# Masking the diagonal blocks of the geometric exponents on VectorE instead of GpSimd

### What does this kernel compute?

```python
scores = jnp.where(causal, q @ k^T * scale, -inf); attn = softmax(scores); out = attn @ v
qp = einsum('bhtd,hd->bht', q[..., :3], head_dirs)
kp = einsum('bhtd,hd->bht', k[..., :3], head_dirs)
geo = qp[..., :, None] * kp[..., None, :]
geo = jnp.where(causal, geo, -inf)
geo_out = softmax(geo, axis=-1) @ v
out = out + head_scales * stop_gradient(geo_out - out)
```

### What was edited?

The buffer `diagonal`, GpSimd's two steps that fill it and its affine_select are removed. VectorE's scalar_tensor_tensor now covers the diagonal block too, so that a diagonal step has 512, 384, 256 or 128 columns (before: 384, 256, 128 or none). In those steps it then takes the minimum of the diagonal block and a 128x128 float32 mask `later` (0 where the key may be seen, -1e30 elsewhere), after a wait on its own semaphore. The mask is loaded in the setup. The exponents of allowed pairs are at most 0, as the row `geo[1]` holds the negated extremum, so that the minimum with 0 keeps them. The semaphores between the engines are counted anew, and GpSimd's and SyncE's turns are reordered in places: the row maxima of part 1 are fetched after the pieces of later weights are stored, and the normalising of the last head is ahead of a store of maxima.

```diff
@@ sync: geo_load @@
-                sp.wait_ge(q["geo_ready"], (b - 1) * ROW_STEPS + row_steps(last_of_group[g]) + START)
-                sp.wait_ge(q["diagonal_made"], 4 * ((b - 1) * NG + g) + 4 + START)
+                sp.wait_ge(q["geo_ready"], (b - 1) * NB + last_of_group[g] + 1 + START)
@@ sync: turn @@
                     send(b - 1, NG - 1, (s - 1) % SETS)
-                maxima_in(b, 1)
-                if before:
                     sums_load(b - 1)
                     send_parts(b - 1)
                 if more:
                     geo_load(b + 1, 0)
+                maxima_in(b, 1)
@@ gpsimd @@
-            def make_diagonal(b, g, half):
...
-                blocks, first = diagonal[:, half, :, :], g * GT + 2 * half
-                rows = [geo[:, r, first * P:(first + 2) * P].rearrange("p (t n) -> p t n", t=2) for r in range(2)]
-                keys = kp_t[:, first:first + 2, ds(b, 1)].rearrange("p t o -> p (t o)").unsqueeze(2).to_broadcast([P, 2, P])
-                pool.tensor_tensor(blocks, rows[1], keys, ALU.add).then_inc(q["diagonal_made"], 1)
-                pool.wait_ge(q["diagonal_made"], 2 * n + 1 + START)
-                pool.tensor_tensor(blocks, blocks, rows[0], ALU.mult).then_inc(q["diagonal_made"], 1)
...
-            def send_diagonal(b, g, x):
...
-                pool.affine_select(geo_x[:, i % GSLOTS, off:off + P], diagonal[:, x // 2, x % 2, :], [[1, P]], ALU.is_ge, below,
-                                   base=0, channel_multiplier=-1).then_inc(q["diagonal_out"], 1)
...
             def turn(b, s, k, before, more):
-                for x in range(GT):
-                    send_diagonal(b, 0, x)
                 maxima_out(b, 1)
-                for half in range(2):
-                    make_diagonal(b, 1, half)
                 if more:
...
                     fetch_piece(b)
                 maxima_out(b, 2)
...
+                if before:
+                    normalise(b - 1, (s - 1) % SETS)
                 if more:
                     maxima_out(b + 1, 0)
...
@@ scalar: turn @@
-                    act.wait_ge(q["geo_ready"], b * ROW_STEPS + row_steps(s) + START)
-                    if j >= GT * g:
-                        act.wait_ge(q["diagonal_out"], b * NT + j + 1 + START)
+                    act.wait_ge(q["geo_ready"], b * NB + s + 1 + START)
@@ vector: exponents @@
                 g, j = B_STEPS[i]
-                off = max(0, j - GT * g + 1) * P
-                if off == GTOK:
-                    return
+                off = max(0, j - GT * g) * P
...
-                dve.scalar_tensor_tensor(out[:, off:GTOK], geo[:, 1, at], kp_t[:, j, ds(b, 1)].rearrange("p o -> p o"),
-                                         geo[:, 0, at], ALU.add, ALU.mult).then_inc(q["geo_ready"], 1)
+                ins = dve.scalar_tensor_tensor(out[:, off:GTOK], geo[:, 1, at], kp_t[:, j, ds(b, 1)].rearrange("p o -> p o"),
+                                               geo[:, 0, at], ALU.add, ALU.mult)
+                if j >= GT * g:
+                    diagonals = b * NT + j + 1 + START
+                    ins.then_inc(q["geo_link"], 1)
+                    dve.wait_ge(q["geo_link"], diagonals)
+                    ins = dve.tensor_tensor(out[:, off:off + P], out[:, off:off + P], later[:, :], ALU.min)
+                ins.then_inc(q["geo_ready"], 1)
```

More of the change, by code:

```diff
@@ L84, in __init__ @@
         self.mask_n, self.mask_t = sb("mask_n", [P, P], BF16), sb("mask_t", [P, P], BF16)
+        self.later = sb("later", [P, P])
         self.x3 = sb("x3", [P, B * XS, C])
@@ L180, in _ @@
                 pool.dma_start(S.mask_t[:, :], io["mask_t"]).then_inc(S.attention_masks_in, 16)
+                pool.dma_start(S.later[:, :], io["mask_t"]).then_inc(S.attention_masks_in, 16)
                 pool.wait_ge(norm_done, VAR_DONE)
@@ L766, in attention_phase @@
     ORDER = {item: n for n, item in enumerate(FIRST_ITEMS + [item for b in range(BH) for step in range(NB) for item in max_items(b, step)])}
-    ROW_STEPS = NB - NG
-    def row_steps(i):
-        return sum(j < GT * g + GT - 1 for g, j in B_STEPS[:i + 1])
     last_of_group = [max(s for s, (g, _) in enumerate(B_STEPS) if g == x) for x in range(NG)]
@@ L790, in attention_phase @@
     probs = sb("probs", [P, PSLOTS, 2, GTOK])
-    mask_n, mask_t = S.mask_n, S.mask_t
+    mask_n, mask_t, later = S.mask_n, S.mask_t, S.later
     share, out_t, raw, shares, sums, summed = ahead.share, ahead.out_t, ahead.raw, ahead.shares, ahead.sums, ahead.summed
@@ L796, in attention_phase @@
     geo_x = sb("geo_x", [P, GSLOTS, GTOK])
-    diagonal = sb("diagonal", [P, 2, 2, P])
     a_ps = ps("a_ps", [P, ABANKS, 512])
@@ L924, in _ @@
             sp.wait_ge(S.first["geo_out"], 16 * GROUPS + START)
-            sp.wait_ge(q["kp_steps"], 2 + START)
+            sp.wait_ge(q["kp_kept"], 1 + START)
             for g in range(NG):
@@ L978, in fetch_piece @@
                 pool.dma_start(piece_lo[:, :].bitcast(F32), io["pieces"][ds(k, 1)].rearrange("o p n -> p (o n)")).then_inc(piece_in, 16)
-            below = pool.to_reg(NEG)
-            def make_diagonal(b, g, half):
-                n = 2 * (b * NG + g) + half
-                pool.wait_ge(geo_in[g], 16 * (b + 1) + START)
-                pool.wait_ge(q["diagonal_out"], max(0, 2 * (n - 1)) + START)
-                blocks, first = diagonal[:, half, :, :], g * GT + 2 * half
-                rows = [geo[:, r, first * P:(first + 2) * P].rearrange("p (t n) -> p t n", t=2) for r in range(2)]
-                keys = kp_t[:, first:first + 2, ds(b, 1)].rearrange("p t o -> p (t o)").unsqueeze(2).to_broadcast([P, 2, P])
-                pool.tensor_tensor(blocks, rows[1], keys, ALU.add).then_inc(q["diagonal_made"], 1)
-                pool.wait_ge(q["diagonal_made"], 2 * n + 1 + START)
-                pool.tensor_tensor(blocks, blocks, rows[0], ALU.mult).then_inc(q["diagonal_made"], 1)
-            def send_diagonal(b, g, x):
-                i, off = last_of_group[g] - GT + 1 + x, x * P
-                pool.wait_ge(q["diagonal_made"], 4 * (b * NG + g) + 2 * (x // 2) + 2 + START)
-                pool.wait_ge(q["probs_ready"], b * NB + i - GSLOTS + 1 + PROBS0 + START)
-                pool.affine_select(geo_x[:, i % GSLOTS, off:off + P], diagonal[:, x // 2, x % 2, :], [[1, P]], ALU.is_ge, below,
-                                   base=0, channel_multiplier=-1).then_inc(q["diagonal_out"], 1)
             def turn(b, s, k, before, more):
-                for x in range(GT):
-                    send_diagonal(b, 0, x)
                 maxima_out(b, 1)
-                for half in range(2):
-                    make_diagonal(b, 1, half)
                 if more:
@@ L1012, in turn @@
                     values(b + 1, (s + 1) % SETS)
-                for x in range(GT):
-                    send_diagonal(b, 1, x)
-                if more:
                     fetch_piece(b)
                 maxima_out(b, 2)
[L1018 to L1021, removed]
+                if before:
+                    normalise(b - 1, (s - 1) % SETS)
                 if more:
                     maxima_out(b + 1, 0)
[L1024 to L1031, removed]
             for s in range(SETS):
@@ L1037, in _ @@
             maxima_out(0, 0)
-            pool.wait_ge(q["kp_steps"], 2 + START)
-            for half in range(2):
-                make_diagonal(0, 0, half)
             turns(pool, turn)
@@ L1112, in turn @@
                         weigh(b - 1, (s - 1) % SETS, NB - 1)
-            pe.wait_ge(masks_in, 16 * 2)
+            pe.wait_ge(masks_in, 16 * 3)
             for item in FIRST_ITEMS[:ABANKS]:
@@ L1119, in _ @@
                 last = pe.transpose(turned_ps[:, t, :], dots[:, 1, t * P:(t + 1) * P], S.ident[0:BH, 0:BH])
-            last.then_inc(q["kp_steps"], 1)
+            last.then_inc(q["kp_turned"], 1)
             for item in FIRST_ITEMS[ABANKS:]:
@@ L1161, in turn @@
                         piece_high(b, THIRDS[HIGH_AFTER.index(s)])
-            act.wait_ge(q["kp_steps"], 1 + START)
-            act.activation(kp_t[:, :, :], turned_ps, ACT.Copy).then_inc(q["kp_steps"], 1)
+            act.wait_ge(q["kp_turned"], 1 + START)
+            act.activation(kp_t[:, :, :], turned_ps, ACT.Copy).then_inc(q["kp_kept"], 1)
             for b in range(BH):
@@ L1246, in _ @@
             dve.wait_ge(q["cleared"], 1 + START)
-            dve.wait_ge(masks_in, 16 * 2)
+            dve.wait_ge(masks_in, 16 * 3)
             for item in FIRST_ITEMS:
                 maxima(*item)
-            dve.wait_ge(q["kp_steps"], 2 + START)
+            dve.wait_ge(q["kp_kept"], 1 + START)
             exponents(0, 0)
@@ L1277, in phase_semaphores @@
     S.heads = {n: sem("t_" + n) for n in (
-        "setup a_ready a_used parts_ready values_in max_in st_ready st_used geo_ready diagonal_made diagonal_out probs_ready pv_done o_used max_chain "
```

(3 more changed lines are left out.)

### Where does the old version spend its time?

The page is one execution under the profiler, slowest core; times in us unless marked ns, Lnnn a source line. Parts: engine busy times, 40 slices in busy tenths (PEclk is TensorE's granted clock), DMA queues, the critical chain, the costliest instruction groups (busy, mean ns, idle before and its releaser), DMA issues. The chain is left out here.

```text
span 2653.0 us, 45668 instructions
## 1 busy us (share of the span) xinstructions
PE 2462.6 (93%) x13944; PEld 1518.1 (57%) x13944; DVE 2087.5 (79%) x4213; ACT 1580.2 (60%) x3493; POOL 906.8 (34%) x922
## 2 busy tenths in 40 slices
PE   6676999999999999998999999799889999997998
PEld 3333333333333333355777777588767777775776
DVE  5887898989999999877888888456568888884665
ACT  3442777667777777744766666444356666664442
POOL 2222445554445554455333333100033333330000
PEclk8786999999999999998999999999989999998999
DMA  3344354455445455552000000300020000001111
GB/s 125 122 128 138 101 133 122 127 137 145 127 117 137 122 142 143 168 160 77 23 16 18 16 22 20 124 25 20 0 67 8 10 8 10 8 19 42 59 59 40
DMA packets 124203, 204.40 MB, mean 77 GB/s; under 512 B 22208, under 2 KB 71424, under 8 KB 120736
## 3 DMA queue, kind: packets, MB, share of 16 engines
q1 hardware_dynamic: 111344, 169.86, 23.2%
q0 software_dynamic: 8656, 21.21, 2.9%
q10 hardware_dynamic: 4080, 11.86, 1.2%
HBM read 124.85 MB, written 54.13 MB: 67 GB/s over the span
## 5 line engine op out<-in xcount | busy, mean ns | idle before, releaser
L1150 ACT ACTIVATE probs<-st_ps 128x512 f32<-128x512 f32 (+3 forms) x640 | 339.7, 531 | 268.6 <-PE st_ps L1079 145.3
L1207 DVE SCALAR_TENSOR_TENSOR geo_x<-geo_rows,kp_t 128x512 f32<-128x512 f32 (+3 forms) x576 | 429.6, 781 | 4.7 <-ACT probs L1154 4.7
L1184 DVE TENSOR_REDUCE chunk_max<-a_ps 128x1 f32<-128x512 f32 (+3 forms) x640 | 358.0, 599 | 79.1 <-PE a_ps L1062 75.5
L1154 ACT ACTIVATE probs<-geo_x 128x512 f32<-128x512 f32 (+3 forms) x640 | 360.9, 564 | 2.9 <-DVE geo_x L1207 1.5
L1488 PE MATMUL local_in_ps<-w_local,local_ht 128*128 128x512 f32 x1152 | 321.3, 416 | 9.5 <-ACT local_sq L1629 5.2
L1648 ACT ACTIVATE local_probs<-local_s_ps,local_bias,local_inv 128x256 f32<-128x256 f32 x512 | 284.1, 568 | 15.9 <-DVE local_bias L1746 15.8
L1655 ACT ACTIVATE local_pt<-local_pt_ps 128x512 f32<-128x512 f32 x256 | 145.8, 594 | 211.8 <-PE local_pt_ps L1546 211.8
L1945 PE MATMUL ff_ag_ps<-ff_ht_parts,w 128*128 128x512 f32 (+1 forms) x1056 | 254.9, 399 | 17.6 <-DVE ff_gate L2054 9.3
L1094 PE MATMUL o_ps<-probs,vx_ 128*33 128x512 f32 (+3 forms) x1280 | 267.4, 539 | 0.0
L1094 PE MATMUL o_ps<-probs,vx_first 128*33 128x512 f32 (+3 forms) x1280 | 266.4, 537 | 0.0
L1742 DVE TENSOR_REDUCE local_top<-local_s_ps 128x4 f32<-128x1024 f32 x128 | 156.8, 1225 | 117.9 <-PE local_s_ps L1532 117.9
(11 more groups left out here) (200 smaller groups left out, 4588.6 us busy)
## 6 DMA issues: line engine op xcount, KB each, us to landing
geo_rows<-geo SPq DMA_DIRECT2D x64, 512.0 KB, 7.8
piece_lo<-in_pieces POOLq DMA_DIRECT2D x15, 768.0 KB, 5.7
weight_parts<-piece_hi SPq DMA_DIRECT2D x15, 768.0 KB, 3.4
weight_parts<-piece_lo SPq DMA_DIRECT2D x15, 768.0 KB, 6.1
raw<-out_t SPq DMA_DIRECT2D x128, 64.0 KB
shares_in<-shares SPq DMA_DIRECT2D x64, 128.0 KB, 5.1
q_first<-q_parts SPq DMA_DIRECT2D x24, 256.0 KB, 4.1
k_first<-k_parts SPq DMA_DIRECT2D x24, 256.0 KB, 6.3
```

Source lines behind the costliest of these rows:

```text
L1150: act.activation(probs[:, s % PSLOTS, 0, off:GTOK], st_ps[:, (b * NB + s) % STBANKS, off:GTOK], ACT.Exp).then_inc(q["st_used"], 1)
L1154: act.activation(probs[:, s % PSLOTS, 1, off:GTOK], geo_x[:, s % GSLOTS, off:GTOK], ACT.Exp).then_inc(q["probs_ready"], 1)
L1184: dve.reduce_max(chunk_max[:, it, c:c + 1], a_ps[:, n % ABANKS, 0:width], AX.X).then_inc(q["a_used"], 1)
L1207: dve.scalar_tensor_tensor(out[:, off:GTOK], geo[:, 1, at], kp_t[:, j, ds(b, 1)].rearrange("p o -> p o"), geo[:, 0, at], ALU.add, ALU.mult ...
```

### What were the times without the change?

| | |
|---|---|
| median of 3 runs (lowest, highest) | 2662.52 us (2654.78, 2665.61) |
| profiled execution, its own time | 2654.78 us |
| span of the profile | 2653.0 us |
| busy over the span: PE, DVE, ACT, POOL | 93%, 79%, 60%, 34% |
| busy in 700 to 900 us: PE, DVE, ACT, POOL | 197.02, 183.87, 142.36, 98.63 us of 200 |
| granted clock of TensorE in 700 to 900 us | 1.00 |
| copies of a head's values by GpSimd in 500 to 1100 us (L957, one a turn) | 10 |

### What did the forecast say?

VectorE was taken to bound the attention stage: 8.7 us added less 5.0 saved, net 3.7 us a turn, 59 in 16; idle time gives back 32, leaving some 27 us. Forecast 2688 us, range 2642 to 2725.

### Faster or slower?

Change in run time: +1.7%.

The changed kernel takes 2701.64 us (median of 4 runs, 2698.32 to 2711.17) against 2661.2 us for the kernel before: ratio 1.0166, 95% interval 1.0148 to 1.0183, so slower by about 44 us (the two medians lie 40 us apart; the ratio rests on more executions). The forecast was 2688 us. The profiled execution has a span of 2704.5 us, 51.5 us longer than before; what the traces show as lost is therefore a little more than the medians do.

What follows compares the result with a forecast made beforehand.

Steps and rivals of the forecast that it cites:

- VectorE sets the pace in the attention stage: Attention stage: VectorE, busy 184 of 200 us, bounds the time; about 4.5 us of its idle time in a 60 us turn.
- What interference would give back: VectorE's exponents, with most of GpSimd's two-input work gone: 4.8 plus 1.4 less about 1.2 us, 5.0 us saved a turn.
- What was added: VectorE's diagonal steps: four 512-column exponents, 2.8 us, and 16 minima with semaphore waits, 5.9 us; together 8.7 us a turn.
- What idle time gives back: VectorE's idle time, 4.5 us a turn: less jitter gives back about 2 us a turn, 32 us.
- The new order of the transfers is worth next to nothing: Transfers: their new order, like the removed waits of ScalarE on GpSimd, was put at next to nothing.
- The strongest way to the other side: TensorE and VectorE: without GpSimd's holds nearly all idle time goes, 4.5 us a turn against 3.7 added; about 2648 us; faster 0.27.

### Why was the prediction right in its direction, and where it missed?

**The main cause.** The kernel became slower because VectorE's added work makes TensorE wait at the start of each turn. The change moved 5.1 us of busy time a turn onto VectorE (51.9 to 57.0 us, in the turns behind the first), and 38 of the 45 us lost in 15 turns came in the first four steps of a turn. There the diagonal steps of groups 3 and 0 lie side by side, together with the row maxima and VectorE's share in splitting later weights into two parts (a subtraction `piece_lo`), and TensorE needs only 4.7 us for these four steps when nothing holds it up (2.0 and 2.7 us), against about 6 us for four steps in the middle of the turn. TensorE then waited up to 1.9 us for a bank that VectorE had to free (before up to 1.0), and in nine of the 15 turns its granted clock fell to 0.50 behind that wait. With the diagonal blocks of groups 0 and 3 left out altogether, and the old order of the transfers, the kernel took 2633.05 us (ratio 0.9899) against 2701.64 us (1.0166). With the blocks of groups 1 and 2 left out instead, and the new order, it still took 2695.04 us (1.0141), and its first four steps were as long as in the changed kernel.

**"VectorE sets the pace in the attention stage": wrong as a statement on the whole stage.** It was read from a busy share of 92% and from short waits. Most pairs of steps take the same time to 0.05 us before and after, with 5 us a turn more work on VectorE. Taking VectorE's busy time from 757 to 714 us of 800, by leaving out the blocks of groups 1 and 2, gained at most 7 us; the fastest variant, 2633.05 us, had it at 760 us. A high share on one engine said nothing of where its delay counts.

**What interference would give back: mis-sized.** The prediction took 4.8 us a turn from 24 full exponents, 0.2 us each, and 5.0 us in all. The mean fell from 893 to 819 ns: 24 x 0.07 = 1.8 us, and the narrower ones gave 1.1 us, about 2.9 us together. There were two errors. The undisturbed time was read as 0.695 us, half of a timeline row of two exponents, 1.39 us; VectorE's consecutive records overlap, and an exponent that meets nothing on GpSimd has a record of 0.74 us, so that 24 x 0.15 = 3.6 us was the most there was to gain. Nor was that pair alone: GpSimd's add for the diagonal blocks ran beside it and took 1.99 us instead of 0.62, so there it was GpSimd that was held up. Of the full exponents that met just one instruction of the work that the change removes, a 128x256 add or multiply, 53 in 600 us took 0.73 us as if alone. And the largest holds came from work that stayed: 11 exponents that met the normalising of a finished head had a mean of 2.78 us before, which is 22 of the 37 us that full exponents lost to GpSimd in 600 us. After the change the normalising still costs 10 exponents 1.1 us each and 10 more 1.0 us, 2.2 us a turn, to which 0.9 us for the value copy comes. The prediction had put both together at 1.2 us, though the one collision that it read, 3.87 us for two exponents instead of 1.39, had cost 2.5 us and comes once a turn.

**What was added: nearly right.** Four more full exponents and 16 minima, with the waits between, were put at 8.7 us a turn; they measured 4 x 0.82 + 16 x 0.345 = 8.8 us and 0.6 us of waits (5.5 us before 160 minima). The 8.8 us less the 2.9 us given back would be 5.9 us of busy time a turn, where 5.1 us were measured: the subtraction in the splitting of weights fell from 0.79 to 0.68 us, three times a turn, which is 0.3 us, and the rest is not resolved. In the average minimum hides one in 16 that took 1.15 us, held by GpSimd's copy of the values, which had moved from 6 to 8 us behind the start of the turn to 3.5 to 5 us with the change. With that copy later in the turn every minimum took 0.29 us and the kernel 2694.12 us (1.0134).

**What idle time gives back: right size, by chance.** 5.1 us of work a turn became 3.2 us of time (57.0 to 60.2 us a turn), so about 2.0 us were absorbed, as forecast. But the forecast spread this over the turn, and it was absorbed in the middle, almost fully, while the start of the turn grew by 2.5 us, half of it through the clock. The forecast had 1.7 us a turn and the turns grew by 3.2 us: the interference term, too large by 2.1 us, accounts for that difference and a little more. That the forecast came within 14 us owes something to luck, as it had neither the place of the loss nor the clock.

**TensorE's clock: not in the sum at all.** With six throw-away matmuls in the idle time the clock stayed at 1.00 and the kernel took 2684.97 us (1.0110), about 15 us less, with VectorE's work unchanged. By the trace about half of the loss in the first four steps, 19.3 of 38.2 us, hung on it. The Trainium skill, page "TensorE: Matmul & The Clock Gate", section "HAM oscillation — how this bites in real kernels", tells of a kernel whose TensorE is throttled again at each wait for a DMA and starts its next piece of work slow. This trace agrees in part: the second pair of steps took 5.04 to 5.06 us where the clock was at 0.50 for 6.8 us and 3.03 us where it stayed at 1.00, but four of 14 waits of about 1.9 us had no fall behind them.

**"The new order of the transfers is worth next to nothing": right for this kernel, wrong as a judgement.** The order put back alone gave 2699.6 us (1.0144), not told from no difference. But with the blocks of groups 0 and 3 left out and the new order kept, TensorE waited for the row maxima, which are fetched about 11 us into the turn instead of 8, behind 2 MB of other transfers, and the kernel took 2696.87 us; with the old order 2633.05 us. The order was a second limit just behind the first, worth 64 us once the first was gone, the falls of the clock behind these waits included.

**The strongest way to the other side** was that nearly all of VectorE's idle time would vanish. It did not: it fell from 72 to 43 us in 800. In the run that took 2633.05 us it was still 40 us while TensorE was busy for 799.5, so what is left lies in steps in which TensorE has more to do than VectorE.

What stays open: why the clock falls in some turns and not in others, with the same wait of 1.9 us in front, and in the kernel before in two of five turns with a wait of 1.0 us; and how the 8 us that the held minimum is worth divide between the hold and the clock, as both moved together. That the exponents could be masked on VectorE in another way without adding to the start of the turn was not tried. Nor was the run with the blocks of groups 1 and 2 left out and the old order of the transfers, the counterpart of the fastest one: that the middle of the turn is worth little rests on the run with the new order, and on the steps in its trace.

### What carries over to other kernels?

Before work moves to an engine, ask in which steps the other engines wait for it, and price only these: compare the time of each step over several turns, not the busy share of the stage. Work taken off one engine brings back only the interference of the instructions that go, so sort the held instructions by what ran on the other engine at the time. Where a fix at one place brings nothing, look for the loss at the next place; a transfer put behind larger ones may wait there.

### What did the runs show of the hardware?

- GpSimd and VectorE hold each other up when VectorE reads two inputs from SBUF, but often only one of them pays. Two exponents took 1.39 us as usual while a GpSimd add of 0.62 us beside them took 1.99 us; other exponents of 0.74 us rose to 2.78 us beside GpSimd's 128x1024 multiply and the addition behind it, and a minimum of 0.29 us rose to 1.15 us beside a copy with one input. With the copy later in the turn the same minimum took 0.29 us beside GpSimd's issue of a DMA, so it is the copy that holds it. Reductions out of PSUM were not touched (those of 128x512 took 0.67 to 0.69 us with and without GpSimd at work). The Trainium skill, page "GPSIMD Engine Reference", section "Specifications", has GpSimd's SBUF interfaces shared with VectorE, in contention with its instructions of two SBUF inputs; the trace agrees.
- TensorE's clock could fall to half behind a wait of 1.9 us, for 3.4 or 6.8 us in the record of one execution, and in the kernel before twice behind a wait of 1.0 us, for 3.4 us. Filling the wait with useless matmuls was a gain of about 15 us in 2700, and in the record of that run the clock did not fall once in the turns behind the first.
- The 38.2 us lost at the start of 15 turns held two costs of about equal size, TensorE's waits and its clock. The second doesn't show as idle time; what shows it is the granted clock, 0.97 in place of 1.00 over 800 us.
